# Recommendation tower: late stages one quarter earlier, and separate programs from the last quarter on

## The diff under test

The late stages' lags are one step shorter (6 to 11 in place of 7 to 12), so that tile 14 (of 0 to 15) begins its layer on pairs in the last quarter's step. The loop ends before the last quarter, and each engine then has a list of its own. In that list the last quarter is projected into the two banks that held the transposes, and it no longer waits for the first three terms' low part. The last two quarters' products are brought to the pairs' layout by TensorE (`regroup`, 16 matmuls with slices of the identity for each quarter, into unused columns of the two `gram_bank`s) in place of the trips through DRAM. The last tile's late stages have banks of their own, so they do not wait for those of tile 14. The part of the first hidden layer that reads only the dense input is run ahead of the part that reads the normalized results, and in the last tile the first two hidden layers are handed on slice by slice. The loop bodies of ScalarE and VectorE are otherwise put into small functions; the split of the pairs comes behind the first copy of the fold on ScalarE, and ahead of the next quarter's products on VectorE.

```diff
--- before.py
+++ after.py
@@ -49,8 +49,8 @@
 QUARTERS = TILES * NQ
 XC = 3 * P
 
-LAG_PAIRS, LAG_INTERACT, LAG_TURN, LAG_HIDDEN1, LAG_HIDDEN2, LAG_OUT = 7, 8, 9, 10, 11, 12
-STEPS = QUARTERS - NQ + LAG_OUT + 1
+LAG_PAIRS, LAG_INTERACT, LAG_TURN, LAG_HIDDEN1, LAG_HIDDEN2, LAG_OUT = 6, 7, 8, 9, 10, 11
+LAST = QUARTERS - 1
...
-        turn_bank = ctx.enter_context(nc.psum_tensor("turn_bank", [P, 512], F32))
-        prod_bank = ctx.enter_context(nc.psum_tensor("prod_bank", [P, 512], F32))
+        row_banks = ctx.enter_context(nc.psum_tensor("row_banks", [P, 1024], F32))
+        turn_bank, prod_bank = row_banks[:, 0:512], row_banks[:, 512:1024]
...
+        h1_banks = [fold_bank, turn_bank, prod_bank, gram_bank[0]]
+        h2_banks = [gram_bank[1], y_banks[:, 0:512]]
+        z_last, turn_last = y_banks[:, 0:512], y_banks[:, 512:1024]
...
         def by_residue(ap):
             return ap.rearrange("p k (j g) -> p k j g", g=GR)
+
+        def moved(u):
+
+            return gram_bank[u % 2][:, GQ * GC:GQ * GC + 4 * GQ * RK].rearrange("p (j g k) -> p j g k", j=4, g=GQ)
+
+        def of_quarter(ap, u, n=1):
+            return ap[:, :, u * GQ:(u + n) * GQ, :]
...
-            for q in range(QUARTERS):
+            for q in range(LAST - 1):
                 i, u = divmod(q, NQ)
...
-            def interact(i, ks):
-                if ks[0] == 0:
+            def interact(i, ks, bank=tower_bank):
+                if i < TILES - 1 and ks[0] == 0:
                     await_(pe, yv_out, i)
                     pe.wait_ge(pairs_out, i + 1)
                 for k in ks:
                     for n, (u, w) in enumerate(((pairs_hi, wl_hi), (pairs_hi, wl_lo), (pairs_lo, wl_hi))):
-                        mm = pe.matmul(tower_bank[:], u[:, :, :, k].rearrange("p j g -> p (j g)"), w[:, k, :],
+                        mm = pe.matmul(bank[:], u[:, :, :, k].rearrange("p j g -> p (j g)"), w[:, k, :],
                                        start=(k == 0 and n == 0), stop=(k == QK and n == 2))
                 if ks[-1] == QK:
                     mm.then_inc(z_done, 1)
...
-            for q in range(STEPS):
-                last = q == QUARTERS - 1
-                if q < QUARTERS:
-                    turn(q)
-                if 1 <= q <= QUARTERS:
+            for q in range(LAST):
+                turn(q)
+                if q >= 1:
                     if q == 1:
                         pe.wait_ge(s_bias, 1)
                     take_high(q - 1)
 
-                if not last:
-                    first_part(q)
-                if q < QUARTERS:
-                    g_product(q)
-                if 1 <= q <= QUARTERS:
+                first_part(q)
+                g_product(q)
+                if q >= 1:
                     project(q - 1)
-                if 2 <= q < QUARTERS + 2:
+                if q >= 2:
                     if q == 3:
                         pe.wait_ge(s_wl_ready, 1)
                     gram(q - 2)
                 if q == 1:
                     setup_products()
-                if not last:
-                    second_part(q)
-                if q < QUARTERS:
-                    if q == 0:
-                        pe.wait_ge(s_fold_ready, 1)
-                    fold(q)
-                if last:
-                    first_part(q)
-                    second_part(q)
+                second_part(q)
+                if q == 0:
+                    pe.wait_ge(s_fold_ready, 1)
+                fold(q)
                 if (i := late_tile(q, LAG_TURN)) is not None:
                     turn_z(i)
                 if (i := late_tile(q, LAG_HIDDEN2)) is not None:
                     last_layer(i)
+
+            def project_last():
+
+                pe.wait_ge(emb_scaled, LAST + 1)
+                terms = [(bs_rows, wsum_rows[:].rearrange("p s q -> p (s q)")), (wg_hi, fold_hi[:]),
+                         (wg_lo, fold_hi[:]), (wg_hi, fold_lo[:])]
+                for n, (w, f) in enumerate(terms):
+                    if n == 3:
+                        pe.wait_ge(fold_out, LAST + 1)
+                    for h in range(2):
+                        rows = slice(h * D, (h + 1) * D)
+                        mm = pe.matmul(row_banks[:, h * 512:(h + 1) * 512], w[rows, :], f[rows, :],
+                                       start=(n == 0), stop=(n == len(terms) - 1))
+                mm.then_inc(y_done, 1)
+
+            def regroup(q):
+                u = q % NQ
+                pe.wait_ge(gram_out, q + 1)
+                for r in range(4):
+                    for j in range(4):
+                        mm = pe.matmul(moved(u)[r * PR:(r + 1) * PR, j, :, :].rearrange("p g k -> p (g k)"),
+                                       identity[:, j * PR:(j + 1) * PR],
+                                       gram_s[:, u, r, :, :].rearrange("p g k -> p (g k)"), start=True, stop=True)
+                mm.then_inc(regroup_done, 1)
+
+            def terms_of_hidden1(i, k):
+                hi = z_hi[:, k, :] if k < KO else dense_hi[:, k - KO, samples(i)]
+                lo = z_lo[:, k, :] if k < KO else dense_lo[:, k - KO, samples(i)]
+                return (w1_hi, hi), (w1_lo, hi), (w1_hi, lo)
+
+            def hidden1_dense(i, banks):
+
+                for m in range(KH1):
+                    for k in range(KO, KO + KD):
+                        for n, (w, u) in enumerate(terms_of_hidden1(i, k)):
+                            fresh = k == KO and n == 0 and (m == 0 or banks[m] is not banks[m - 1])
+                            pe.matmul(banks[m][:, m * P:(m + 1) * P], w[:, k, m * P:(m + 1) * P], u, start=fresh,
+                                      stop=False, skip_group_check=True)
+
+            def hidden1_z(i, banks, m):
+                for k in range(KO):
+                    for n, (w, u) in enumerate(terms_of_hidden1(i, k)):
+                        mm = pe.matmul(banks[m][:, m * P:(m + 1) * P], w[:, k, m * P:(m + 1) * P], u, start=False,
+                                       stop=(k == KO - 1 and n == 2), skip_group_check=True)
+                return mm
+
+            before, final = TILES - 2, TILES - 1
+            turn(LAST)
+            take_high(LAST - 1)
+            interact(before, (0,))
+            g_product(LAST)
+            project(LAST - 1)
+            gram(LAST - 2)
+            interact(before, (1,))
+            fold(LAST)
+            interact(before, (2,))
+            take_high(LAST)
+            project_last()
+            interact(before, (3, 4))
+            gram(LAST - 1)
+            hidden1_dense(before, [fold_bank] * KH1)
+            turn_z(before)
+            gram(LAST)
+            regroup(LAST - 1)
+            pe.wait_ge(z_parts, before + 1)
+            for m in range(2):
+                hidden1_z(before, [fold_bank] * KH1, m)
+            regroup(LAST)
+            for m in range(2, KH1):
+                mm = hidden1_z(before, [fold_bank] * KH1, m)
+            mm.then_inc(h1_done, 1)
+            pe.wait_ge(pairs_out, TILES + 2)
+            interact(final, range(RK), z_last)
+            hidden2(before, (0, 1))
+            turn_z(final, turn_last)
+            pe.wait_ge(h1_out, before + 1)
+            hidden1_dense(final, h1_banks)
+            last_layer(before)
+            pe.wait_ge(z_parts, final + 1)
+            for m in range(KH1):
+                hidden1_z(final, h1_banks, m).then_inc(h1_part, 1)
+            for m in range(KH2):
+                for k in range(KH1):
+                    pe.wait_ge(h1_part_out, k + 1)
+                    mm = pe.matmul(h2_banks[m][:, 0:P], w2_sb[:, k, m * P:(m + 1) * P], h1_last[:, k, :],
+                                   start=(k == 0), stop=(k == KH1 - 1))
+                mm.then_inc(h2_part, 1)
+            for k in range(KH2):
+                pe.wait_ge(h2_part_out, k + 1)
+                mm = pe.matmul(turn_last[0:1, 0:P], w3_sb[:, k:k + 1], h2_last[:, k, :], start=(k == 0),
+                               stop=(k == KH2 - 1))
+            mm.then_inc(yv_done, 1)
...
-            for q in range(STEPS):
+            def y_copy(t, bank=tower_bank, at=H2):
...
+            def pairs_upper(src, u, n=1):
+                act.activation(of_quarter(pairs_hi, u, n), src, ACT.Copy).then_inc(pairs_high, 1)
+
+            before, final = TILES - 2, TILES - 1
+            y_copy(before - 1)
+            turn_out(LAST)
+            fold_lower(LAST - 1)
+            root_1(LAST)
+            squares(LAST - 1)
+            gram_copy(LAST - 2)
+            fold_upper(LAST)
+            root_2(LAST - 1)
+            fold_lower(LAST)
+            squares(LAST, row_banks)
+            z_root(before)
+            root_2(LAST)
+            gram_copy(LAST - 1)
+            z_scale(before)
+
+            act.wait_ge(regrouped[final % 2], 256 * (final // 2) + 128)
+            pairs_upper(of_quarter(pairs[final % 2], 0, 2), 0, 2)
+            z_upper(before)
+            gram_copy(LAST)
+            act.wait_ge(regroup_done, 1)
```

(148 more changed lines are left out.)

99 lines of the change are left out of this document (52 added, 47 removed).

## The program it belongs to

```python
x = layer_norm(dense_t @ Wd.T, gd, bd)
y = layer_norm(jnp.einsum('bnd,ed->bne', sparse_t, Ws), gs, bs)
y = jnp.einsum('bne,pn->bep', y, Wsi)
y = layer_norm(y, gsi, bsi)
T = jnp.concatenate([x[:, None, :], jnp.swapaxes(y, 1, 2)], axis=1)
Z = jnp.einsum('bnd,bmd->bnm', T, T)
out = layer_norm(Z[:, TRIL_I, TRIL_J] @ Wl.T, gl, bl)      # 512 wide, 384 are kept
h = jnp.concatenate([out[:, :384], dense_t], axis=1)
h = jnp.maximum(h @ W_top1 + b_top1, 0.0)                  # 768 -> 512
h = jnp.maximum(h @ W_top2 + b_top2, 0.0)                  # 512 -> 256
y = h @ W_top3                                             # 256 -> 1
```

## Baseline

| what | value |
|---|---|
| median of 3 runs | 580.26 us (579.17 to 581.58) |
| profiled execution | 582.14 us, span 580.3 us |
| TensorE busy | 487.2 us (84%) |
| GpSimd busy | 400.0 us (69%) |
| VectorE busy | 391.5 us (67%) |
| ScalarE busy | 323.4 us (56%) |
| chain that ended last, share of the span | GpSimd 52%, issue 18%, TensorE 14%, VectorE 7%, ScalarE 5%, DMA 2% |

### One profiled run, no edit

How to read it: one execution, slowest core, us unless ns; L and a number is a source line. 1 busy time by engine, 2 the same in 40 slices (tenths; PEclk the granted TensorE clock), 3 DMA queues, 4 the chain that set the end, 5 groups by cost and what they waited for, 6 DMA issues and landing times.

```text
span 580.3 us, 19064 instructions
## 1 busy us (share of the span) xinstructions
PE 487.2 (84%) x8007; PEld 365.5 (63%) x8007; DVE 391.5 (67%) x674; ACT 323.4 (56%) x824; POOL 400.0 (69%) x420
## 2 busy tenths in 40 slices
PE   0478778998989999898988889988888888988766
PEld 0345456676767676767666676757666676856545
DVE  2787788767777767677676776667775776767510
ACT  1323655656665656656565656556565666555531
POOL 5777877777777777777777777777777777774000
PEclk9979889999999999999999999999999999999997
DMA  8111223232322222222223222322223222222100
GB/s 322 25 28 32 51 45 61 51 60 48 58 50 55 52 59 52 50 56 52 53 53 59 49 58 45 62 49 51 52 50 60 49 57 47 50 51 43 22 16 1
DMA packets 64984, 31.67 MB, mean 55 GB/s; under 512 B 45058, under 2 KB 57603, under 8 KB 64644
## 3 DMA queue, kind: packets, MB, share of 16 engines
q0 software_dynamic: 13312, 13.66, 13.6%
q1 hardware_dynamic: 51156, 13.80, 11.2%
q10 hardware_dynamic: 432, 3.01, 1.3%
HBM read 25.16 MB, written 5.25 MB: 52 GB/s over the span
## 4 chain that ended last, share of the span: by engine, by line
POOL 52%; issue 18%; PE 14%; DVE 7%; ACT 5%; DMA 2%; SPq 0%; ACTq 0%
POOL emb L280 52%; PE tower_bank L386 2%; PE tower_bank L406 2%; PE prod_bank L332 2%; DMA ids_sb<-in_ids 2%; DVE var L768 1%; PE y_banks L362 1%; PE gram_bank L432 1%; PE fold_bank L343 1%; ACT square L572 1%; PE tower_bank L416 1%; ACT fold_hi L611 1%; DVE prod L744 1%; DVE var L747 1%; PE gram_bank L373 1%
## 5 line engine op out<-in xcount | busy, mean ns | idle before, releaser
L280 POOL DMA_INDIRECT emb<-in_table,ids_sb x390 | 375.1, 962 | 118.9 <-issue 118.3
L507 ACT ACTIVATE std<-var,eps 128x32 f32<-128x32 f32 (+2 forms) x128 | 39.8, 311 | 153.3 <-DVE var L747 100.7
L744 DVE TENSOR_TENSOR prod<-prod_bank,emb 128x512 f32<-128x512 f32 (+1 forms) x64 | 37.8, 591 | 105.5 <-PE prod_bank L332 78.5
L343 PE MATMUL fold_bank<-fold_w,emb_n 128*128 128x192 f32 (+4 forms) x512 | 85.6, 311 | 14.5 <-DVE emb_n L763 14.0
L343 PEld LDWEIGHTS fold_bank<-fold_w,emb_n 128*128 128x128 f32 x512 | 78.6, 194 | 18.3 <-DVE emb_n L763 12.8
L768 DVE TENSOR_REDUCE var<-square 128x32 f32<-128x1024 f32 x64 | 78.1, 1220 | 10.6 <-ACT square L572 4.9
L739 DVE TENSOR_TENSOR tt<-y_banks,rstd 128x1024 f32<-128x1024 f32 x64 | 77.9, 1217 | 0.6
L332 PE MATMUL prod_bank<-gram_w,emb_t 128*128 128x128 f32 x416 | 62.9, 291 | 10.5 <-ACT emb_t L534 9.1
L332 PEld LDWEIGHTS prod_bank<-gram_w,emb_t 128*128 128x128 f32 x416 | 52.9, 196 | 21.7 <-ACT emb_t L534 21.6
L572 ACT ACTIVATE square<-y_banks 128x1024 f32<-128x1024 f32 x64 | 64.3, 1005 | 1.8 <-PE y_banks L362 1.8
L373 PEld LDWEIGHTS gram_bank<-tt 128*32 128x32 f32 x4096 | 44.6, 111 | 29.7 <-issue 27.8
(11 more groups left out here) (141 smaller groups left out, 952.1 us busy)
## 6 DMA issues: line engine op xcount, KB each, us to landing
emb<-in_table,ids_sb POOLq DMA_INDIRECT x390
bounce<-gram_s SPq DMA_DIRECT2D x64, 80.0 KB
pairs<-bounce SPq DMA_DIRECT2D x256, 20.0 KB
dense_in<-in_dense_t SPq DMA_DIRECT2D x16, 128.0 KB
wl_sb<-in_wl ACTq DMA_DIRECT2D x1, 1280.0 KB, 6.9
w_sb<-in_w ACTq DMA_DIRECT2D x1, 1280.0 KB, 10.9
w_sb<-in_w SPq DMA_DIRECT2D x1, 512.0 KB, 11.5
emb<-in_table,first_sb POOLq DMA_INDIRECT x26
```

Source lines behind the costliest of these rows:

```text
L280: pool.indirect_dma_start(emb[i % 2][:, k, h, :], None, table[:, :], bass.IndirectOffsetOnAxis(ap=at, axis=0)).then_inc(gathered[i % 2][m] ...
L343: mm = pe.matmul(fold_bank[:, c * PR:(c + width) * PR], merged(emb_n[:, k:k + 1, :, :]), fold_w[:, k, s0:s0 + width, :].rearrange("p s q - ...
L744: dve.tensor_tensor(merged(prod[:, c, :, :]), prod_bank[:, 0:len(CG[m]) * P], merged(emb[i % 2][:, c, :, :]), ALU.mult).then_inc(prod_done, 1)
```

## Forecast, written ahead of the run

The prediction took GpSimd's gather pace to bound the kernel, with gains only in the tail: 9.5 + 4.1 + 1.4 + 1.0 - 0.6 = 15.4 us, so 564.8 us, with a range of 561 to 569.5 us.

## Timing with the edit

The edit hardly moved the run time (-0.22%).

The changed kernel takes 579.25 us (median of 20 runs, 578.32 to 581.48) against 580.83 us for the kernel before in the same runs (578.72 to 581.9). The ratio is 0.9978, with a 95% interval of 0.9968 to 0.9988: faster by a fifth of a per cent, where 2.7% had been forecast. The profiled execution took 580.83 us, with a span of 579.0 us.

What follows compares the result with a forecast made beforehand.

Steps and rivals of the forecast that it cites:

- The gathers set the pace, so the loop gains nothing: Loop: GpSimd starts a gather every 1.25 us without a wait; the change leaves that pace alone, so nothing is gained.
- The tail: From the last gather's start at 530.13 to the span's end at 580.3 us: everything the change can win, 15.4 us.
- the regroup by TensorE and the free banks: Last tile in the tail: its layer on pairs would start near 551 instead of 560.51, 9.5 us saved.
- The products: Last tile in the tail: ready some 2 us earlier, with free banks and no tile 13 work in the step.
- regroup and split: Last tile, between products and layer on pairs: an estimated 1.7 us, against 5.3 us for the trip through DRAM.
- The part from the layer on pairs to the end: End of the tail: 4.1, 1.4 and 1.0 us saved, 0.6 us lost to tile 14's last layer standing ahead.
- handing slices on: Last tile's second layer: about 5 of its 16 matmuls (2.07 us) left exposed, 1.4 us saved.
- The rectifiers: Last tile's layers in the tail: about 1 us saved, alongside handing slices on.
- The clock term: Last tile's first layer: with the gap filled, 36 matmuls at the higher clock take 2.1, not 6.26 us; 4.1 us saved.
- The way to the other side: Tail: tile 14's stages hold back the last quarter, leaving about 580 us; chances given: same 0.02, slower 0.02.

## Review

### Why the prediction was wrong

The main cause: the change made the loop slower, by 1.3 us for each tile (31.3 us became 32.6), and this ate what the tail gained. A tile's gathers take 32.5 us. The loop begins about 20 us behind the gathers, behind the tile in which the weights are prepared as well; before, it caught up until it stood 4 us behind, by 1.2 us with each tile once it ran evenly, and after the change it stays 15.5 to 16.5 us behind to the end. So the last quarter was taken up at 546.7 us in place of 534.15, 12.6 us later, against 13.9 us gained behind it. Of the 12.6 us, 5.0 us were there by quarter 12 of 64, behind the two tiles in which the late stages begin (2.0 us with the shorter lags alone, 2.6 us with the pairs' split put back); the 1.3 us a tile added 6.6 us from there to quarter 32, where the kernel before had caught up, and 1.0 us came behind that. With only the places of the pairs' split put back, the changed kernel took 568.39 us (0.9787 of the kernel before), 11 us less and 3.6 us above the forecast of 564.8 us, and took up the last quarter only 0.8 us later than the kernel before; with only the loop's part of the change put into the kernel before, that took 590.47 us (1.0175 of its time).

- **"The gathers set the pace, so the loop gains nothing": this is the step that failed.** It was right that GpSimd's pace stays and that the last gather starts at the same time (530.25 us against 530.13). But it put the loop's part of the sum at nothing, and so took for granted that the loop also loses nothing, as though it had room to spare. The runs showed a loss of 12.6 us there. The chain of waits put 52% on GpSimd, which tells who was last at the end, not by how much: the other engines needed 31.3 us for a tile against the gathers' 32.5, a margin of under 4%, and they needed it to make up for a late start. The margin can be read in the trace of the kernel before, where ScalarE's copies of the transposes for two tiles in a row come 31.3 us apart while the loop catches up.

- **A line of the diff that the prediction did not price.** The change moves the two halves of the pairs' split: ScalarE's to behind its first copy of the fold, VectorE's to the head of the next step, ahead of that step's products. TensorE runs the first slice of the layer on pairs ahead of the next quarter's product, so it waited 0.77 us there, four times in four tiles, and the product, VectorE's products behind it and the fold all waited with it. These two moves cost 1.13 us for each tile (32.60 us against 31.47 with them put back). The shorter lags, the conspicuous part of the change, cost 0.16 us by themselves (31.46 us against 31.30 in the kernel before). The two are not independent: with the old lags the same moves cost 0.7 us for each tile (32.00 us).

- **What the 1.13 us consist of** is shown in part. With the first slice of the layer on pairs moved behind the product, a tile took 32.04 us: 0.56 us was TensorE's wait at the slice. In that run the product waits 0.40 us for a copy of ScalarE that stands behind ScalarE's half of the split; this is read from the trace and was not tried by itself, and a wait of that kind, of 0.3 us, is in the kernel before too. In the changed kernel the step two quarters later also takes 8.84 us against 8.48 with the split put back: there TensorE's run of 72 small matmuls for the products of pairs took 1.17 us in place of 0.81, with "issue" (a wait for nothing that the profile shows) inside it. Why is left open.

- **The tail was sized nearly right, in part because misses cancelled.** The tail, from ScalarE's copy of the last quarter's transposes to the end, was to win 15.4 us; it won 13.9, and 15.3 in the run with the split put back, where tile 14's subtraction is done ahead of it (46.2 us became 30.9). The last tile's layer on pairs started 18.0 us behind that copy in place of 26.4: the regroup by TensorE and the free banks won 8.3 us against the forecast 9.5. The products were ready 2.3 us earlier, as forecast, but regroup and split took 3.2 us against the estimated 1.7, with 1.1 us of matmuls of tile 14's first layer ahead of the regroup and 1.1 us behind it. The part from the layer on pairs to the end was to win 5.9 us and won 5.6 (19.8 us became 14.2). In it, handing slices on was to leave about 5 of the second layer's 16 matmuls in the chain and win 1.4 us; all 16 stayed there, since TensorE takes them up behind the whole first layer, and 0.2 us was won (2.07 us became 1.86). The rectifiers gave 1.5 us where 1.0 was forecast. Not all of the 13.9 us is due to the separate programs: with only the loop's part of the change, the old programs' tail was already 4.5 us shorter.

- **The clock term came out at its size, but its reason is not shown.** The last tile's first layer took 6.26 us for 60 matmuls at a granted clock of 0.54, mostly the lower of the clock's two levels (1.2 and 2.4 GHz); the 36 that are left took 2.11 us at 1.00, the higher one, against a forecast of 2.1. The prediction had the dense matmuls and tile 14's second layer fill the gap ahead of it, and they do: 4.17 us busy of 4.30, where the chain of before has 0.56 us of TensorE between 563.96 us, when the layer on pairs ended, and 567.58 us, when the first layer began. The two stretches, kernel before and changed kernel (stretch, its length, busy time of TensorE, its weight loads, VectorE, ScalarE and GpSimd, granted clock, DMA share, GB/s):

```profile
567.50:573.90 6.40, 6.25 (x60) 6.08 (x60) 0.02 (x1) 0.04 (x1) 0.00 (x0) 0.54 0.01 3
```

```profile
568.00:572.30 4.30, 4.17 (x48) 3.59 (x48) 0.72 (x2) 2.57 (x7) 0.00 (x0) 1.00 0.00 0
572.30:574.50 2.20, 2.20 (x39) 2.20 (x39) 0.00 (x0) 1.51 (x5) 0.00 (x0) 1.00 0.01 3
```

But the gap need not be filled for this. With the shorter lags alone in the kernel before, and with the loop's whole part of the change there, TensorE was as idle in the gap (0.55 and 0.57 us busy in 3.6), and the 60 matmuls took 3.54 us in both, at a granted clock of 1.00. So 2.7 of the 4.1 us came in those two profiled runs without it, and only the 24 matmuls taken out of the chain, 3.54 less 2.11 or 1.4 us, are sure. What holds the clock up there stays open, and the forecast of 4.1 us was met partly by luck.

- **The way to the other side was looked for in the wrong place.** The rival had tile 14's stages hold back the last quarter inside the tail, for a time of about 580 us. The time did come out near there (579.25 us), but the tail held; the loss came in the tiles ahead of it.

### What to carry to other kernels

When one engine paces a loop and the others follow, measure how much faster the others are: their period while they catch up from a late start, against the pace of the first. Here a margin of 1.2 us in 32.5 was gone with two small moves, and a start-up delay of many microseconds then lasted to the end. Price every line that a diff moves inside a loop, however small, before the tail that the change is about: here the two halves of one small split, moved by part of a step to where TensorE waits for them ahead of its next product, cost about 11 us.

### What the runs showed of the hardware

A gather that GpSimd starts while VectorE subtracts the pairs ends late. The first row of each pair is the subtraction, the second the gather: kernel before, then changed kernel.

```profile
250.71 0.76 DVE L791 TENSOR_TENSOR pairs_lo<-pairs,pairs_hi 128x640 f16<-128x640 f32 x1
...
251.25 1.04 POOL L280 DMA_INDIRECT emb<-in_table,ids_sb  x1 [0.30 <-issue]
```

```profile
253.78 0.82 DVE L960 TENSOR_TENSOR pairs_lo<-pairs,pairs_hi 128x640 f16<-128x640 f32 x1
...
254.40 1.03 POOL L296 DMA_INDIRECT emb<-in_table,ids_sb  x1 [0.30 <-issue]
```

Other gathers take 0.94 us. Here they end 0.82 us (252.29 less 251.47) and 0.83 us (255.43 less 254.60) behind the subtraction's end, and so does the gather of 1.35 us in the run with the first slice of the layer on pairs moved behind the product (0.82 us behind). The subtraction itself is not stretched: it takes 0.82 to 0.83 us in the changed kernel with a gather beside it and 0.82 us in the last quarter, where none is left. A gather that starts just ahead of the subtraction is not stretched either, and neither is the subtraction beside it, as a pair in the run with the split's new places alone shows:

```profile
446.98 0.94 POOL L280 DMA_INDIRECT emb<-in_table,ids_sb  x1 [0.30 <-issue]
```

```profile
447.07 0.82 DVE L744 TENSOR_TENSOR pairs_lo<-pairs,pairs_hi 128x640 f16<-128x640 f32 x1
```

A small effect that fits with this: in the changed kernel one gather in each tile is pushed, 26 of them take 32.60 us, the same as the loop's period, and the loop's distance behind the gathers stays at 15.5 us from tile to tile. That the push keeps the two in step was not tried.

The Trainium skill, in "SBUF — State Buffer", section "SBUF: two separate sides", says that VectorE and GpSimd share a pair of ports as an exclusive lock, and names a VectorE operation with two inputs in SBUF as one that can take it, against a GpSimd operation that reads SBUF. The trace agrees in one direction: this subtraction has both inputs in SBUF, the gather reads its row numbers there, and a gather that starts second ends 0.82 us behind the subtraction. The same section of the Trainium skill has whoever comes second fully blocked; here the subtraction begins at 447.07 us while a gather runs beside it to 447.92 us and takes its 0.82 us all the same, so for this pair the measurement decides, and only the gather is held up.
